# First transfers in another order, and the last quotients ahead of a refinement, in a vision tower on one core

## The edit

`patches` of load 0 becomes SyncE's first transfer, with the bias columns and the positions behind it. The token weights become ScalarE's first transfer, with the centring matrix behind them on a semaphore of its own. ScalarE issues the eight other weights in its turn 2, ahead of the first squares. The turning of two weights goes from turn 4 to turn 7, the masks from 5 to 8, and the first pair's bias from 8 to 9. At the end VectorE forms the quotients of the last load ahead of the refinement of the load before it, behind a wait for the refinement of load 29.

```diff
--- before.py
+++ after.py
@@ -293,10 +293,11 @@
             first_ps = ctx.enter_context(nc.psum_tensor("first_ps", [128, 512], F32))
             qk_stored = sem("qk_stored")
 
-            AT_TURN, AT_MASKS, AT_BIAS, AT_Q, AT_Y, AT_K, AT_V, AT_REST = 4, 5, 8, 10, 11, 12, 14, 15
+            AT_TURN, AT_MASKS, AT_BIAS, AT_Q, AT_Y, AT_K, AT_V, AT_REST = 7, 8, 9, 10, 11, 12, 14, 15
 
             wt_in = sem("wt_in")
             attn_in = sem("attn_in")
+            centre_in = sem("centre_in")
             pos_in = sem("pos_in")
             rest_in = sem("rest_in")
             load_in = [sem(f"load_in{s}") for s in range(RAW)]
@@ -321,12 +322,12 @@
 
             @block.sync
             def _(sp):
-                sp.dma_start(wt_sb[:, :, :], w_tok.rearrange("k p d -> p k d")).then_inc(wt_in, 16)
-                sp.dma_start(col_sb[:, :], cols).then_inc(pos_in, 16)
-                sp.dma_start(posb[:, :], pos.partition_broadcast(D)).then_inc(pos_in, 16)
                 for n in range(LOADS):
                     after(sp, emb_done, n - RAW + 1)
                     sp.dma_start(patches[:, n % RAW, :, :], xp[n]).then_inc(load_in[n % RAW], 16)
+                    if n == 0:
+                        sp.dma_start(col_sb[:, :], cols).then_inc(pos_in, 16)
+                        sp.dma_start(posb[:, :], pos.partition_broadcast(D)).then_inc(pos_in, 16)
                 sp.wait_ge(cb_stored, 1)
                 for m in range(2):
                     sp.dma_start(cb_dram[m], cb_sb[32 * m:32 * m + H, :]).then_inc(cb_out, 16)
@@ -339,15 +340,18 @@
 
             @block.scalar
             def _(act):
-                act.dma_start(wq_sb[:, :], wq).then_inc(attn_in, 16)
-                act.dma_start(wk_sb[:, :], wk).then_inc(attn_in, 16)
-                act.dma_start(centre_raw[:, :], centring).then_inc(attn_in, 16)
-                act.dma_start(wv_sb[:, :], wv_t).then_inc(rest_in, 16)
-                act.dma_start(wd_sb[:, :], wd_t).then_inc(rest_in, 16)
-                act.dma_start(gw_sb[:, :], gate_t).then_inc(rest_in, 16)
-                act.dma_start(eye[:, :], ident).then_inc(rest_in, 16)
-                act.dma_start(eb_sb[:, :], ebias.partition_broadcast(128)).then_inc(rest_in, 16)
-                act.dma_start(pow_sb[:, :], powers).then_inc(rest_in, 16)
+                def other_weights():
+                    act.dma_start(wq_sb[:, :], wq).then_inc(attn_in, 16)
+                    act.dma_start(wk_sb[:, :], wk).then_inc(attn_in, 16)
+                    act.dma_start(wv_sb[:, :], wv_t).then_inc(rest_in, 16)
+                    act.dma_start(wd_sb[:, :], wd_t).then_inc(rest_in, 16)
+                    act.dma_start(gw_sb[:, :], gate_t).then_inc(rest_in, 16)
+                    act.dma_start(eye[:, :], ident).then_inc(rest_in, 16)
+                    act.dma_start(eb_sb[:, :], ebias.partition_broadcast(128)).then_inc(rest_in, 16)
+                    act.dma_start(pow_sb[:, :], powers).then_inc(rest_in, 16)
+
+                act.dma_start(wt_sb[:, :, :], w_tok.rearrange("k p d -> p k d")).then_inc(wt_in, 16)
+                act.dma_start(centre_raw[:, :], centring).then_inc(centre_in, 16)
                 act.preload_act_table_set("natural_log_exp_and_others")
 
                 def squares(n):
@@ -367,11 +371,13 @@
                     act.activation(inv_std[:, n % 2, :], log_var[:, n % 2, :], ACT.Exp,
                                    scale=-0.5).then_inc(inv_ready, 1)
 
-                act.wait_ge(attn_in, 48)
+                act.wait_ge(centre_in, 16)
                 act.activation(centre[:, :], centre_raw[:, :], ACT.Copy)
                 act.activation(half_centre[:, :], centre_raw[:, :], ACT.Copy, scale=-0.5).then_inc(centre_ready, 1)
                 act.wait_ge(consts, 1)
                 for n in range(LOADS + 3):
+                    if n == 2:
+                        other_weights()
                     if n >= 2 and n - 2 < LOADS:
                         squares(n - 2)
                     if n >= 3:
@@ -478,7 +484,7 @@
                     if n >= 2:
                         variance(n - 2)
                     if n == AT_TURN:
-                        pe.wait_ge(attn_in, 48)
+                        pe.wait_ge(attn_in, 32)
                         pe.wait_ge(rest_in, 16 * 6)
                         pe.transpose(first_ps[:, 0:D], wq_sb[:, :], eye[:, :])
                         pe.transpose(first_ps[:, D:2 * D], wk_sb[:, :], eye[:, :]).then_inc(qk_turned, 1)
@@ -551,8 +557,11 @@
                 for n in range(LOADS + 3):
                     if 1 <= n <= LOADS:
                         tokens(n - 1)
-                    if n >= 3:
+                    if 3 <= n < LOADS + 2:
                         ratios(n - 3)
+                    if n == LOADS + 1:
+                        dve.wait_ge(normed, LOADS - 2)
+                        ratios(n - 2)
                     if n >= 3:
                         refine(n - 3)
                     if n == AT_MASKS:
```

## The program it belongs to

```python
def tok(x, W, b, cls_token, pos_emb):
    patches = ...                                   # [64, 143, 768]
    proj = jnp.einsum('bnp,dp->bnd', patches, W) + b
    return jnp.concatenate([cls, proj], axis=1) + pos_emb

def _layernorm(x, axis=-1, eps=1e-05):
    m = jnp.mean(x, axis=axis, keepdims=True)
    v = jnp.var(x, axis=axis, keepdims=True)
    return (x - m) / jnp.sqrt(v + eps)

h = tok(x, ...)
h = h + attn(_layernorm(h), ...)
h = h + ffn(_layernorm(h), ...)
```

## Baseline

| | |
|---|---|
| time, median of 3 executions | 1001.84 us (1000.23 to 1002.61) |
| the profiled execution's own time | 999.09 us |
| its span in the profile | 997.3 us |
| first stage in it | 0 to 139.5 us |
| TensorE busy, whole span | 922.3 us, 92% |
| VectorE, ScalarE, GpSimd busy | 681.0, 647.7, 650.7 us |
| granted TensorE clock, mean | 0.961 |

### One profiled run, no edit

How to read it: one execution, slowest core, us unless ns; L and a number is a source line. 1 busy time by engine, 2 the same in 40 slices (tenths; PEclk the granted TensorE clock), 3 DMA queues, 4 the chain that set the end, 5 groups by cost and what they waited for, 6 DMA issues and landing times. The chain is left out here.

```text
span 997.3 us, 24517 instructions
## 1 busy us (share of the span) xinstructions
PE 922.3 (92%) x6928; PEld 837.3 (84%) x6928; DVE 681.0 (68%) x2493; ACT 647.7 (65%) x2228; POOL 650.7 (65%) x660
## 2 busy tenths in 40 slices
PE   5999979999999999999969965999998999999997
PEld 4777859999999999999959824898998988989897
DVE  2565557777777777777744486778676777777756
ACT  1334348999989999989945342576665666656655
POOL 1444448778887778887755265677685776767655
PEclk9999989999999999999978965999999999999999
DMA  9667513343333344333311002232332333332322
GB/s 338 235 212 243 192 53 111 120 132 129 109 110 110 117 131 132 110 109 109 109 62 73 1 13 77 99 125 101 130 127 77 121 126 108 138 111 103 123 101 93
DMA packets 30634, 120.21 MB, mean 121 GB/s; under 512 B 3578, under 2 KB 15098, under 8 KB 26106
## 3 DMA queue, kind: packets, MB, share of 16 engines
q1 hardware_dynamic: 28440, 113.05, 33.0%
q10 hardware_dynamic: 2018, 5.13, 1.4%
HBM read 112.56 MB, written 5.60 MB: 118 GB/s over the span
## 5 line engine op out<-in xcount | busy, mean ns | idle before, releaser
L1336 POOL TENSOR_TENSOR hidden_lo<-hidden,hidden_hi 128x384 fp32r<-128x384 f32 x216 | 239.0, 1107 | 114.4 <-ACT hidden_hi L1447 112.6
L856 ACT ACTIVATE probs<-probs,neg_max 128x144 f32<-128x144 f32 x576 | 230.8, 405 | 2.5 <-DVE neg_max L948 2.3
L1505 DVE TENSOR_TENSOR silu<-silu,gates 128x384 f32<-128x384 f32 x192 | 127.9, 666 | 89.0 <-ACT silu L1433 55.2
L1433 ACT ACTIVATE silu<-g_ps 128x384 f32<-128x384 f32 x216 | 105.3, 488 | 82.1 <-PE g_ps L1375 81.2
L1447 ACT ACTIVATE hidden_hi<-hidden 128x384 fp32r<-128x384 f32 x216 | 113.3, 525 | 62.2 <-DVE hidden L1476 54.1
L762 PEld LDWEIGHTS attn_ps<-k_sb,y 128*128 128x128 f32 x1024 | 137.4, 192 | 7.2 <-issue 0.4
L762 PE MATMUL attn_ps<-k_sb,y 128*128 128x144 f32 x1024 | 142.8, 288 | 0.0
L698 POOL TENSOR_TENSOR probs<-probs,inv_sum 128x1152 f32<-128x1152 f32 x64 | 135.2, 2112 | 0.0
L948 DVE CUSTOM_DVE_ANT_0 probs<-attn_ps,bias 128x144 f32<-128x144 f32 x512 | 126.8, 299 | 11.7 <-PE attn_ps L762 10.8
L1476 DVE TENSOR_TENSOR hidden<-silu,u_ps 128x384 f32<-128x384 f32 x216 | 119.5, 553 | 14.3 <-PE u_ps L1375 2.6
L856 ACT ACTIVATION_READ_ACCUMULATOR probs<-probs,neg_max 128x1 f32 x576 | 110.1, 191 | 0.0
(11 more groups left out here) (196 smaller groups left out, 2144.3 us busy)
## 6 DMA issues: line engine op xcount, KB each, us to landing
bias<-cb_dram SPq DMA_DIRECT2D x32, 1152.0 KB
gates<-gates_dram SPq DMA_DIRECT2D x48, 768.0 KB, 4.1
patches<-xp SPq DMA_DIRECT2D x32, 858.0 KB, 4.5
bias_rest<-cb_dram SPq DMA_DIRECT2D x64, 72.0 KB
out<-resid ACTq DMA_DIRECT2D x6, 768.0 KB, 3.9
gu_raw<-egu_t SPq DMA_DIRECT2D x1, 2176.0 KB, 8.0
down_raw<-ed_t SPq DMA_DIRECT2D x1, 1088.0 KB, 10.2
cb_dram<-cb_sb SPq DMA_DIRECT2D x64, 4.5 KB
```

The costliest lines, as they stand in the source:

```text
L856: a = act.activation(probs[:, par, m, t, :], probs[:, par, m, t, :], ACT.Exp, bias=neg_max[:, par, m, t:t + 1], scale=-1.0, accum_out=row_ ...
L1336: pool.tensor_tensor(hidden_lo[:, s, :], hidden[:, s % 2, :], hidden_hi[:, s, :].bitcast(F32), ALU.subtract).then_inc(hidden_split, 1)
L1505: dve.tensor_tensor(silu[:, s % 2, :], silu[:, s % 2, :], gates[:, bass.ds(b + s * XC, XC)], ALU.mult).then_inc(gates_free if last else ga ...
```

## A guess before measuring

TensorE was taken to set the pace, about 3.6 us a load, between its wait for the first load and the first stage's last link. The sum was 1001.84 - 3.0 (start) - 1.2 (end) = 997.6 us, range 995.4 to 1000.0.

## Timing with the edit

Run time stayed within half a per cent, down by 0.29%.

The changed kernel takes 998.5 us (median, 997.83 to 999.15) against 1001.76 us of the kernel before (1000.16 to 1002.61). The ratio is 0.9971 with a 95% interval of 0.9962 to 0.998, so 2.9 us less, between 2.0 and 3.8. (The two medians differ by 3.3 us; gains in this text go by the ratio.) The forecast was 997.6 us.

The account below looks back on a forecast made before the run.

Parts of the forecast that it names:

- The first product at 7.2 us, 3.0 us gained: Kernel start: with 1.34 MB in front and the rate dip filled, TensorE's first product moves from 10.26 to 7.2 us.
- Putting off the small weights as a part of the gain: Kernel start: ScalarE's old queue, 0.41 MB and 1.8 us of all sixteen engines, mostly leaves the front, filling the dip.
- The positions and the eight issues in time: Early first stage: positions needed only 5 us after TensorE's start; eight issues take about 4.5 us, with room before the squares.
- The pace in between: First stage between start and end: TensorE sets the pace, about 3.6 us a load, and nothing is added to it.
- The end, 1.2 us: First stage's end: last quotient starts at 136.1, not 137.34; the same 1.72 us chain reaches 137.8, 1.2 us gained.

## Review

### Why the prediction was right, and where two of its steps were not

**The measured outcome.** The kernel became 2.9 us faster (2.0 to 3.8; medians 1001.76 and 998.5 us) for two reasons, both in the first stage. TensorE's first product starts at 8.74 us instead of 10.26 (1.5 us; 1.4 in a second pair of traces, 8.50 and 9.86), because the first patches are issued at 0.75 us instead of 2.31 and land at 5.55 instead of 10.1; the token weights, now the last to land, release it. And at the end of the stage the last inverse is followed by the last refinement after 2.04 us instead of 2.99 (0.95 us). With the start changed alone the kernel was 1.2 us faster (0.4 to 2.1); with the end alone no difference could be measured in the times (0.4 us less, between 1.8 less and 1.1 more), while its trace had the same shortened chain, 2.05 us. The two single changes add up to 1.6 us, below the 2.9 of both together but inside the intervals.

It was not the 384 KB of token weights that held the patches back in the kernel before. With the weights put in front of the patches again on the same queue, and the bias columns and positions still behind them, the first patches landed at 6.9 us and the first product started at 7.00, 3.26 us earlier than in the kernel before and 1.74 earlier than in the changed one. So moving the token weights to ScalarE's queue cost time, and the gain came from the rest of the new order. What remains as its source is the columns and positions, now behind the patches, or ScalarE's small weights, now issued later. The rates point to the columns and positions: the slow stretch lay from 4 to 7 us in the kernel before (206, 109 and 222 GB/s), from 6 to 8 with the positions behind the first patches (58 and 214), from 8 to 10 with them behind the second (133 and 203), and stayed from 6 to 8 when the small weights were issued early again (64 and 195). No run separates the two ahead of the patches, so this stays open.

**The first product at 7.2 us, 3.0 us gained: wrong, half of it came.** The step that failed is the estimate of the first product by bytes: 1.34 MB in front, on a ramp of so many GB/s. It took for granted that what is issued first lands first, across both queues, and that TensorE starts when the sum of bytes has moved. In the trace the patches landed at 5.55 us, 1.6 us ahead of the 7.2 us forecast for both, and the weights at 8.65, and the weights released TensorE. The two transfers went on different queues, and the engines' time was not shared out by need: from 3.5 to 4.5 us the patches' queue had 85.7% of it and the weights' 9.5%. Then the second patches, issued at 2.14 us on SyncE's queue, took turns with the last packets of the weights. With the second patches held until the weights were there, the weights landed at 6.85 us and the first product started at 6.89; with the weights in front of the patches on the same queue it started at 7.00. Both are 0.2 to 0.3 us ahead of the forecast, so the bytes in front were reckoned well, and the order of arrival was not. The Trainium skill, page "DMA: Bandwidth & Descriptors", section "Queues, rings and completion order", says that each DMA engine goes round its queues by packets; the trace agrees in kind: from 3.5 to 4.5 us the weights' queue moved 52 packets, 0.03 MB, beside 51 packets, 0.35 MB, of the patches'.

**Putting off the small weights as a part of the gain: wrong.** The prediction took the 0.41 MB and 1.8 us of engine time of ScalarE's old queue, all but the centring matrix, out of what goes in front. With all eight issued behind the centring matrix again, the first product came at 8.80 us instead of 8.74, and the first patches landed at 5.55 us in both. They were behind the token weights on the same queue in both cases, and it was SyncE's queue that delayed those. What the eight cost the kernel before, where ScalarE issued them from 0.74 us while the patches still stood behind other transfers, no run shows.

**The positions and the eight issues in time: right.** The positions landed at 8.87 us, the first sum was at 13.37. ScalarE issued its eight transfers from 9.11 to 13.16 us, 4.05 us for the 4.5 forecast, ahead of the first squares at 16.53.

**The pace in between: right.** From the first sum to the quotient of load 30 it took 119.67 us (13.37 to 133.04), before 119.66 (15.58 to 135.24). The turns that were moved cost nothing.

**The end, 1.2 us: the mechanism right, the size 0.95.** The quotient of the last load started 0.11 us behind its inverse, not 0.03. And GpSimd's last product took 1.00 us instead of 0.79, because the refinement that had been ahead of it now runs beside it (134.78 to 135.24 us). With the new order in the kernel before, the two products again took 1.94 us together, and with the old order in the changed kernel the last one took 0.79. The Trainium skill, page "SBUF — State Buffer", section "Who interferes with whom", says that a VectorE operation with both inputs in SBUF contends with GpSimd's reads; the refinement is one, and the trace agrees on GpSimd's side, while the refinement kept its 0.46 us. By the exclusive lock of which that section of the Trainium skill speaks, the product would, as an estimate, have waited for the whole rest of the refinement, 0.36 us; here it grew by 0.21, and the measurement stands.

**Why the total lay in the range.** The forecast was 4.2 us below 1001.84, against 2.9 measured, and its range went down to a gain of 1.8 us. That width, and no right reckoning of the start, is why a start of half the size still fell inside. The two mechanisms are worth 2.3 to 2.5 us by the traces (1.4 to 1.5 and 0.95), which is within the measured 2.0 to 3.8, near its lower edge. In the profiled pair the first sum came even 2.2 us earlier (13.37 and 15.58): 0.69 of that is that TensorE's first products went faster, and this cannot be credited to the change: the same start with the old end took 5.50 us from product to sum instead of 4.63. What remains between 2.4 and the 2.9 of the ratio is inside the interval, and it stays open whether anything stands behind it. Nor do the times always follow the first stage: with the positions behind the second patches the last refinement came 2.4 us earlier than in the kernel before, and the times showed no gain (ratio 1.0006, 0.9987 to 1.0024).

### What to carry to other kernels

Adding up bytes gives the time at which a set of transfers can be there, but not which one comes last: large packets on one queue hold back small ones on another. Issue what the first product needs on one queue, in the order of need, or hold the next large transfer until the small one has landed, and look at what ended the first wait. When a start gets faster after several transfers were moved, put each of them back by itself: here the one that looked heaviest, the 384 KB in front, was not the one that had cost the time. When a chain is shortened by moving one operation beside another engine's, price that engine's operation with the neighbour, and judge a change of 0.3% by repeated times, since two traces with equal spans can hide it.

### What the runs showed of the hardware that was not expected

- TensorE's first products start half a microsecond apart and later a quarter: rows at 9.86, 10.33 and 10.81 us in the changed kernel, then six within 1.61 us from 12.69. The granted clock reads 1.00, the 2.4 GHz level, in each microsecond from 8 to 17 us, though the spacing has the ratio of the two levels, 1.2 and 2.4 GHz, behind an idle start; that it is the clock is inferred from the ratio. The phase is not the same length in each execution: the first sum came 4.63, 4.66, 5.05, 5.17, 5.32, 5.50, 5.69 and 5.80 us behind the first product in eight traces, 4.63 and 5.50 of them with identical code and transfers up to there. The Trainium skill, page "TensorE: Matmul & The Clock Gate", section "What's actually happening", has it that the number of slow products at a kernel's start differs from run to run, and these traces agree.
- At the start the rates fell to 58 and 214 GB/s for two slices although 858 KB of patches were already issued; the dip followed the positions when they were moved (133 and 203 GB/s, two slices later). The engines were half idle in it in the changed kernel (0.47 to 0.58 busy from 6 to 7 us), but in the kernel before SyncE's queue had 95.6% of their time from 5 to 6 us and moved 0.09 MB in it. Why is open.
- The last stage, not touched by the change, took between 372.4 and 376.2 us from the first to the last of GpSimd's low parts in the eight traces. What sets it is open.
